# A recurrent layer's group loop written out, and side work of the groups moved to other slots

### What is the reference?

```python
# mixer, per batch row; 48 heads of 64 channels, state 128
xn = rms(x) ; z, xc, B, C, dt = split(xn @ in_proj_w.T)
xc = silu(conv_b + sum(conv_w[:, k] * xp[:, :, k:k + s] for k in range(4)))
dA = exp(A * dt) ; h = dA * h + B[..., :, None] * x[..., None, :]   # per token
y  = einsum('bhnp,bhn->bhp', h, C) + D * x
out = x + (rms(y) * silu(z)) @ out_proj_w.T
# feed-forward: every weight is rounded once
wq = round(tanh(w / (mean(abs(w)) + 1e-8))) * arctanh(mean(abs(w)))
```

### Which lines change?

All twelve groups are written out, so there is no loop and every wait is on a constant. The four pieces move from slots 4, 7, 13, 15 to 4, 4, 7, 15, and the rounding on VectorE from the middle of the slot to its end; pieces are now written to two buffers in turn. The split of the four input weight tiles moves from slots 8, 9, 10, 11 to 8, 11, 12, 12; on VectorE three of the four stand at the end of the slot. The parameters move from slot 10 to 11. Loads, stores and their waits follow.

```diff
--- before.py
+++ after.py
@@ -519,7 +519,7 @@
...
         inv_now = sb("inv_now", [P, 1])
-        piece = sb("piece", [P, PIECE], BF16)
+        piece = sb("piece", [P, 2, PIECE], BF16)
         conv = sb("conv", [P, 2, GT, SEQ])
@@ -553,7 +553,8 @@
...
         par_in = sem("par_in")
-        tanh_done, piece_done, piece_stored = sem("tanh"), sem("piece"), sem("pstored")
+        tanh_done, piece_done = sem("tanh"), sem("piece")
+        piece_stored = [sem(f"pstored{i}") for i in range(2)]
         cum_in, e_in = sem("cum_in"), sem("e_in")
@@ -582,21 +583,19 @@
...
 
-        PIECE_SLOTS = (4, 7, 13, 15)
+        PIECE_SLOTS = (4, 4, 7, 15)
+        PIECE_STAGE = (0, 1, 1, 0)
+        WI_SLOTS = (8, 11, 12, 12)
 
...
 
-        def groups(eng, body):
-
-            for s in range(-4, SLOTS):
-                body(0, s)
-            with eng.Fori(1, GROUPS - 1) as g:
-                for s in range(SLOTS):
+        def groups(body):
+
+            for g in range(GROUPS):
+                for s in range(0 if g else -4, SLOTS if g < GROUPS - 1 else SLOTS + 2):
                     body(g, s)
-            for s in range(SLOTS + 2):
-                body(GROUPS - 1, s)
 
@@ -620,23 +619,28 @@
...
                 elif n < 4:
-                    wait(sp, piece_done, 4, g, n - 1)
+                    wait(sp, piece_done, 4, g, (1, 3)[n - 2])
                 else:
...
 
-                if i >= 2 and not exists(g, SLOTS):
-                    wait(sp, piece_done, 4, g, i - 1)
+                if i < 2:
+                    wait(sp, w_lo_done, 6, g, 4 + i + 1)
+                elif i == 2:
+                    wait(sp, piece_done, 4, g, 2)
+                elif exists(g, SLOTS):
+                    wait(sp, w_lo_done, 6, g, 4 + 5)
                 else:
-                    wait(sp, w_lo_done, 6, g, 4 + i + 1 + (2 if i >= 2 else 0))
-                sp.dma_start(stage[:, i % 2, 0:PIECE], d["w_ffn"][g, :, i * PIECE:(i + 1) * PIECE]
-                             ).then_inc(raw_in[i % 2], 16)
+                    wait(sp, piece_done, 4, g, 1)
+                sp.dma_start(stage[:, PIECE_STAGE[i], 0:PIECE], d["w_ffn"][g, :, i * PIECE:(i + 1) * PIECE]
+                             ).then_inc(raw_in[PIECE_STAGE[i]], 16)
 
...
                 wait(sp, piece_done, 4, g, i + 1)
-                sp.dma_start(d["tern"][g, :, i * PIECE // 2:(i + 1) * PIECE // 2], piece[:, :].bitcast(F32)).then_inc(piece_stored, 16)
+                sp.dma_start(d["tern"][g, :, i * PIECE // 2:(i + 1) * PIECE // 2], piece[:, i % 2, :].bitcast(F32)
+                             ).then_inc(piece_stored[i % 2], 16)
 
@@ -676,19 +680,8 @@
...
 
-                if s == 5:
-                    store_piece(g, 0)
-                if s == 8:
-                    store_piece(g, 1)
-                if s == 14:
-                    store_piece(g, 2)
-                if s == 1 and not (isinstance(g, int) and g == 0):
-                    store_piece(g - 1, 3)
                 if s == SLOTS + 1:
                     store_piece(g, 3)
-                if s == 0:
-                    for n in range(2):
-                        load_weights(g, n, d["w_out"][g, n])
                 if -1 <= s and exists(g, s + 2):
@@ -697,14 +690,26 @@
...
                     load_e(g, s + 1)
-                if s in (2, 3):
-                    load_piece(g, s - 2)
-                if s == 12:
-                    for i in (2, 3):
+                if s == 0:
+                    for n in range(2):
+                        load_weights(g, n, d["w_out"][g, n])
+                    if g > 0:
+                        store_piece(g - 1, 3)
+                if s == 2:
+                    for i in range(2):
                         load_piece(g, i)
-                if s in (6, 8, 9, 10) and exists(g, SLOTS):
-                    j = (6, 8, 9, 10).index(s)
+                if s == 5:
+                    load_piece(g, 2)
+                if s in (5, 8, 9, 11) and exists(g, SLOTS):
+                    j = (5, 8, 9, 11).index(s)
                     load_weights(g, j + 2, d["w_in"][g + 1, j])
+                if s == 5:
+                    for i in range(2):
+                        store_piece(g, i)
+                if s == 8:
+                    store_piece(g, 2)
+                if s == 13:
+                    load_piece(g, 3)
                 if s == 4 and exists(g, SLOTS):
@@ -712,8 +717,9 @@
...
                     sp.dma_start(h_first[:, :, :], d["h_first"][g + 1]).then_inc(h_in, 16)
-            groups(sp, body)
-            sp.wait_ge(piece_stored, 16 * 4 * GROUPS)
+            groups(body)
+            for i in range(2):
+                sp.wait_ge(piece_stored[i], 16 * 2 * GROUPS)
 
@@ -793,16 +799,16 @@
...
                     split_products(p_o[:, :], (y_hi, w_lo, (w_lo_done, 6, g, 6)), begun=True).then_inc(o_done, 1)
-            groups(pe, body)
+            groups(body)
 
...
 
-                if isinstance(g, int) and g < 0:
+                if g < 0:
                     act.wait_ge(raw_in[n % 2], 16 * (n // 2))
                 else:
-                    wait(act, raw_in[n % 2], 5, g, 2 + (n // 2 + 1 if n < 2 else n // 2 + 2), 16)
+                    wait(act, raw_in[n % 2], 5, g, 2 + (1, 1, 3, 4, 4, 5)[n], 16)
                 if n < 2:
@@ -816,10 +822,11 @@
...
 
-                k_th = (2, 2, 5, 5)[i] if exists(g, SLOTS) or i < 2 else 3
-                wait(act, raw_in[i % 2], 5, g, 2 + k_th, 16)
+                k_th = (2, 2, 3, 5 if exists(g, SLOTS) else 3)[i]
+                at = PIECE_STAGE[i]
+                wait(act, raw_in[at], 5, g, 2 + k_th, 16)
                 wait(act, tables_done, 1, g, 1)
-                act.activation(stage[:, i % 2, 0:PIECE], stage[:, i % 2, 0:PIECE], ACT.Tanh, scale=inv_now[:, 0:1]
+                act.activation(stage[:, at, 0:PIECE], stage[:, at, 0:PIECE], ACT.Tanh, scale=inv_now[:, 0:1]
                                ).then_inc(tanh_done, 1)
@@ -858,8 +865,12 @@
...
                     act.activation(sq[:, :, (s - 1) % 2, :], y[:, :, :], ACT.Square).then_inc(sq_done, 1)
-                if s in PIECE_SLOTS:
-                    piece_tanh(g, PIECE_SLOTS.index(s))
+                for n in range(4):
+                    if s == PIECE_SLOTS[n]:
+                        piece_tanh(g, n)
+                for n in (1, 2):
+                    if s == WI_SLOTS[n] and exists(g, SLOTS):
+                        weight_hi(g, n + 2)
                 i, j, is_x = kind(s)
@@ -877,8 +888,9 @@
...
                         weight_hi(g, n)
-                if 8 <= s < 12 and exists(g, SLOTS):
-                    weight_hi(g, s - 6)
+                for n in (0, 3):
+                    if s == WI_SLOTS[n] and exists(g, SLOTS):
+                        weight_hi(g, n + 2)
                 if j in (1, 2) and exists(g, s + 3):
@@ -892,7 +904,7 @@
...
                                    ).then_inc(xtok_done, 1)
-            groups(act, body)
+            groups(body)
 
@@ -931,8 +943,8 @@
...
                 wait(dve, tanh_done, 4, g, i + 1)
-                wait(dve, piece_stored, 4, g, i, 16)
-                dve.tensor_scalar(piece[:, :], stage[:, i % 2, 0:PIECE], MAGIC, -MAGIC, ALU.add, ALU.add
+                wait(dve, piece_stored[i % 2], 2, g, i // 2, 16)
+                dve.tensor_scalar(piece[:, i % 2, :], stage[:, PIECE_STAGE[i], 0:PIECE], MAGIC, -MAGIC, ALU.add, ALU.add
                                   ).then_inc(piece_done, 1)
@@ -990,13 +1002,11 @@
...
                                       ).then_inc(m_done, 1)
-                if 8 <= s < 12 and exists(g, SLOTS):
-                    weight_lo(g, s - 6)
-                if s in PIECE_SLOTS:
-                    round_piece(g, PIECE_SLOTS.index(s))
                 i, q = s // CHUNKS, s % CHUNKS
...
                     add_output(g, s)
+                if s == WI_SLOTS[1] and exists(g, SLOTS):
+                    weight_lo(g, 3)
                 if s == 1:
@@ -1028,15 +1038,21 @@
...
                     add_output(g, s)
+                for n in (0, 2, 3):
+                    if s == WI_SLOTS[n] and exists(g, SLOTS):
+                        weight_lo(g, n + 2)
+                for n in range(4):
+                    if s == PIECE_SLOTS[n]:
+                        round_piece(g, n)
                 if s == 15 and exists(g, SLOTS):
...
                     tables(g + 1)
-                if s == 10 and exists(g, SLOTS):
+                if s == 11 and exists(g, SLOTS):
 
...
                     parameters(g + 1)
-            groups(dve, body)
+            groups(body)
 
@@ -1072,7 +1088,7 @@
...
 
-            groups(pool, body)
+            groups(body)
 
```

### Where does the old version spend its time?

One profiled execution on the slowest core, in us unless ns is written; L12 is line 12 of the kernel. 1 busy time (PEld: TensorE's weight loads), 2 busy tenths in 40 slices (PEclk: granted clock), 3 DMA queues, 4 the chain that ended last, 5 costly groups with the idle time before them and its releaser, 6 DMA issues. The chain is left out here.

```text
span 1627.0 us, 33111 instructions
## 1 busy us (share of the span) xinstructions
PE 1449.0 (89%) x8683; PEld 1049.3 (64%) x8706; DVE 1322.6 (81%) x2761; ACT 1178.8 (72%) x2889; POOL 550.7 (34%) x631
## 2 busy tenths in 40 slices
PE   3567999999999999999999999999999995389997
PEld 1245777776777777777777777777777774144443
DVE  5933698897988978888888888888888885788886
ACT  3642778787778787787887878878778872278886
POOL 5330233333333333333333323333333332145442
PEclk9998999999999999999999999999999997699999
DMA  8612233333333433333343343433434434400000
GB/s 297 224 52 72 98 118 122 123 121 114 111 117 122 121 112 121 116 123 118 117 122 111 120 125 106 128 113 120 123 108 130 123 90 152 190 8 21 26 19 33
DMA packets 103423, 182.62 MB, mean 112 GB/s; under 512 B 18112, under 2 KB 27712, under 8 KB 101504
## 3 DMA queue, kind: packets, MB, share of 16 engines
q1 hardware_dynamic: 102000, 177.06, 34.5%
q0 software_dynamic: 1280, 4.20, 0.8%
HBM read 165.35 MB, written 15.86 MB: 111 GB/s over the span
## 5 line engine op out<-in xcount | busy, mean ns | idle before, releaser
L835 ACT ACTIVATE m_t<-cum_row,cum_col 128x128 f32<-128x128 f32 x768 | 244.2, 391 | 39.5 <-issue 24.9
L727 PE MATMUL p_proj<-x_hi,wi_hi 128*128 128x512 f32 x768 | 238.4, 432 | 27.3 <-DVE conv L977 19.0
L1055 POOL TENSOR_TENSOR g_lo<-gate,g_hi 128x256 fp32r<-128x256 f32 x192 | 148.5, 773 | 224.7 <-issue 175.9
L973 DVE SCALAR_TENSOR_TENSOR conv<-p_proj,half,conv 128x511 f32<-128x511 f32 (+2 forms) x288 | 214.6, 745 | 6.8
L727 PE MATMUL p_proj<-x_lo,wi_hi 128*128 128x512 f32 x768 | 212.8, 399 | 0.0
L727 PE MATMUL p_proj<-x_hi,wi_lo 128*128 128x512 f32 x768 | 211.2, 397 | 0.0
L1049 POOL TENSOR_TENSOR y_acc<-y_acc,sq 128x256 f32<-128x256 f32 x192 | 142.6, 743 | 149.5 <-ACT sq L860 142.0
L727 PEld LDWEIGHTS p_proj<-x_hi,wi_hi 128*128 128x128 f32 x768 | 138.6, 190 | 69.4 <-DVE conv L977 34.1
L1017 DVE TENSOR_TENSOR c_dec<-e_row,c_t 128x512 f32<-128x512 f32 x192 | 137.0, 713 | 52.3 <-DMA e_row<-ecum_scratch 52.0
L1071 POOL TENSOR_TENSOR h_dec<-h_next,e_row 128x256 f32<-128x256 f32 x96 | 86.4, 901 | 257.7 <-DVE h_next L1024 257.7
L727 PEld LDWEIGHTS p_proj<-x_hi,wi_lo 128*128 128x128 f32 x768 | 145.6, 190 | 35.8
(11 more groups left out here) (182 smaller groups left out, 2901.4 us busy)
## 6 DMA issues: line engine op xcount, KB each, us to landing
cum_row<-cum_scratch SPq DMA_DIRECT2D x192, 256.0 KB, 3.2
e_row<-ecum_scratch SPq DMA_DIRECT2D x192, 256.0 KB, 3.4
w_raw<-in_w_ffn SPq DMA_DIRECT2D x12, 1024.0 KB, 8.1
stage<-in_w_in SPq DMA_DIRECT2D x48, 256.0 KB, 3.5
stage<-in_w_ffn SPq DMA_DIRECT2D x48, 256.0 KB, 3.9
stage<-in_w_out SPq DMA_DIRECT2D x24, 256.0 KB, 3.1
tern_scratch<-piece SPq DMA_DIRECT2D x48, 128.0 KB, 1.8
tern<-tern_scratch SPq DMA_DIRECT2D x12, 512.0 KB, 5.8
```

What stands on the lines that cost most here:

```text
L727: last = pe.matmul(out, w[c], x[c], start=(p == 0 and c == 0 and not begun), stop=(p == len(passes) - 1 and c == len(w) - 1 and not more))
L835: ins = act.activation(m_t[:, (s + 1) % 2, h, :], cum_row[:, h, :], ACT.Relu, scale=-1.0, bias=cum_col[:, at, h:h + 1])
L973: dve.scalar_tensor_tensor(out=cv[:, back:], in0=p_proj[j % 2][:, 0:SEQ - back], scalar=half[:, 6 * j + tap:6 * j + tap + 1], in1=cv[:, ba ...
L1055: pool.tensor_tensor(g_lo[:, (s - 1) % 2, :, :], gate[:, :, :], g_hi[:, (s - 1) % 2, :, :], ALU.subtract).then_inc(glo_done, 1)
```

### How long did it take before?

| what | value |
|---|---|
| time, median of 3 runs | 1627.0 us (1625.66 to 1634.25) |
| the profiled execution | 1628.78 us, span 1627.0 us |
| TensorE matmul busy | 1449.0 us (89%) |
| VectorE busy | 1322.6 us (81%) |
| ScalarE busy | 1178.8 us (72%) |
| GpSimd busy | 550.7 us (34%) |
| granted TensorE clock, mean | 0.976 |

### Faster or slower?

The edit saved 1.7% of the run time.

The changed kernel takes 1601.28 us (median of 4 runs, 1600.13 to 1601.82) where the kernel before takes 1626.69 us (median of 4 runs): the ratio is 0.9833, 95% interval 0.9803 to 0.9863.

The account below looks back on a forecast made before the run. TensorE was taken to set the pace, so only its idle time could be won. From 1627 us, 17 us for written-out groups and 7 us for moved side work came off, giving 1603 us, range 1593 to 1616 us.

Parts of the forecast that it names:

- the groups written out: At the passage to the next pass: nine returns saved at about 1.9 us each give 17 us.
- the moved side work: Low halves, a piece and parameters leave slots 9, 10 and 13: 0.7 us a group, over ten groups 7 us.
- TensorE sets the pace, and only its idle time can be won: Steady mixer: TensorE busy 96.26 of 100 us, so at most 3.7 us in 100, some 37 us over ten groups.
- the price of a return: Passage to the next pass: TensorE loses about 1.9 us a return; by the idle alone 1.6 to 2.7 us.
- The strongest way to slower: Straight code meets code-fetch stops more often, two a group, each costing TensorE 1.9 us: 1639 us; slower had chance 0.05.
- the wait of 2.0 us on VectorE for the high half: VectorE stands 2.0 us a group in mid-slot for wi_hi; that wait goes to a slot's end.
- the pairs in slots 4 and 12: Doubled work fits slots where VectorE has no taps, but may put 1 us or 2 us back in all.

### Why the sum was right and two of its terms were not

The forecast was 1603 us, and 1601.28 us was measured. It was made of 17 us for the groups written out and 7 us for the moved side work. The first is about 32 us and the second is a loss of about 5 us. That their sum came out within 2 us is luck: two errors of opposite sign cancelled.

**TensorE sets the pace, and only its idle time can be won.** Right. From 371 to 1171 us TensorE idled 28.7 us before and 7.6 us after, and 7.5 us with the groups written out and nothing moved. VectorE's busy time in the same stretch was 688.2, 727.7 and 705.8 us.

**The main cause is the loop's return, and it was under-sized.** With all groups written out and nothing else changed the kernel took 1597.15 us against 1628.83 us (ratio 0.9805, 0.9782 to 0.9829). At each return ScalarE stood still for 2.6 to 3.1 us and VectorE for 2.8 to 3.3 us. TensorE's visible wait for ScalarE's x_dec was only 1.63 us, and the prediction priced a return at 1.9 us. But VectorE came out of the stop late and stayed late: TensorE lost 1.7 us in slot 0, 0.5 in slot 1, and 1.0 in slot 2. Its waits for the convolution's taps, which VectorE adds, fell from 13.7 to 4.9 us in eight passes once the returns were gone. Slots 0 to 3 took 27.5 us with a return ahead of them and 24.4 us in the written-out kernel, 3.1 us a return and 28 us for nine. The trace of the kernel before already held this: group 1, the loop's first pass, has no return ahead of it and took 97.1 us, groups 2 to 10 took 99.5 to 100.6. The step that failed is the price of a return, 1.9 us where 3.1 were measured. It was taken from windows of 100 us: 614 matmuls against 601, and idle time as it was recorded there. Matmuls differ in length, and the count in such a window swings by 17 in the changed kernel with the pace nearly unchanged. The time from one slot to the same slot of the next group has no such error.

**What the stop is.** An engine stands still at a return while the code of the pass's top is brought in. With the loop kept, but the return announced to each engine at the top of a pass, the stops vanished, 90 packets of instruction fetch vanished with them (119 on that queue before, 29 after), and the kernel took 1607.04 us against 1628.83 us. Nothing was fetched earlier in their place: between 400 and 1200 us the kernel before fetched 81 packets of code and this one none. What the engines do with the announcement is not shown. Waits on register values are not the cause: with two groups in a pass the groups without a return took 97.2 to 97.7 us on such waits, against 96.9 us with constants. The Trainium skill, "Runtime: NRT & Kernel Launch", section "Instruction fetch mechanics", states that code is fetched ahead only in sequence and that a taken branch to a target outside the window forces a fetch; by that, the trace agrees, with 2.1 to 3.5 us a stop over the runs with a loop. The same section of the Trainium skill gives TensorE a larger instruction memory, 2048 instructions to the 512 of most others. In this kernel TensorE runs about 1,200 matmuls and weight loads in 100 us; it had no stop with one group a pass, and stopped 3.4 us at most with two groups a pass, about 2,400, which fits. For the two others the size alone does not settle it: from 671 to 771 us the trace of the kernel before has 401 instructions of ScalarE and 380 of VectorE, waits and register work included, and both stopped.

**Why longer passes make a return dearer.** With two groups in a pass a return costs 4.4 us and not 3.1. TensorE then stops too, about 3 us, and behind each of the four stops its granted clock was lower: 0.66, 0.83, 0.83 and 0.66 over the 10 us from 464, 665, 863 and 1061 us, where it was 1.00 at returns of the kernel before. That is a part of the time at the lower level of 1.2 GHz; the first four matmuls behind the first stop took 2.07 us where they take 1.27 us in the written-out kernel. By these shares (34, 17, 17 and 34% of 10 us) the clock takes about 2.5 us a return, an estimate; part of it falls into time in which TensorE would have waited for the others anyway, and how the 4.4 us divide is not shown.

**The strongest way to slower did not come.** It had straight code meeting more such stops where TensorE has no lead. The changed kernel fetched 149 packets of code against 143, and from 466 to 1250 us the longest idle time without a visible cause was 0.7 us on TensorE's weight loads and 0.3 us on ScalarE and VectorE (on GpSimd, which has slack, 4.6 us where it was 5.9 before): code that runs straight on was fetched in time.

**The moved side work was forecast to gain 7 us and loses.** With all the moves and the loop kept the kernel took 1634.98 us against 1628.83 us (ratio 1.003, 1.0013 to 1.0047). Two steps failed. First, the wait of 2.0 us on VectorE for the high half was counted as a cost that a place at the slot's end would save. It saved nothing: with all groups written out and the low halves put at the slots' ends the wait vanished, the ratio to the kernel before was 0.9802 where it was 0.9805 without that, and slots 10 and 11 stayed at 13.2 us. The 0.7 us a group that was forecast did appear in slots 10 and 11 of the changed kernel, where side work had left slots 9 and 10. Second, the pairs in slots 4 and 12 were said to fit in, since VectorE has no taps there, and were priced at 1 or 2 us in all; they took about 0.6 us a group, some 6 us. The next slots have taps, and what VectorE carries over delays them. The timeline of the changed kernel in slots 12 to 14:

```profile
638.25 1.93 DVE L919 TENSOR_TENSOR wi_lo<-stage,wi_hi 128x512 fp32r<-128x512 f32 x2
...
640.43 2.31 DVE L985 SCALAR_TENSOR_TENSOR conv<-p_proj,half,conv 128x511 f32<-128x511 f32 x3
642.78 0.16 DVE L989 TENSOR_TENSOR conv<-conv,head_in 128x3 f32<-128x3 f32 x1
643.08 1.18 PE L733 MATMUL p_proj<-x_hi,wi_hi 128*128 128x512 f32 x4
...
649.22 0.35 DVE L989 TENSOR_TENSOR conv<-conv,head_in 128x3 f32<-128x3 f32 x1
649.72 1.17 PE L733 MATMUL p_proj<-x_hi,wi_hi 128*128 128x512 f32 x4
```

Both projections of the lower half start right behind VectorE's last operation on the taps (642.94 to 643.08, 649.57 to 649.72). In written-out code slots 10 and 11 gained 0.7 us a group and slots 4 to 7, 13 and 14 gave back 0.6: the work was shifted, and it also became dearer. In the loop the moves raised VectorE's busy time from 1322.6 to 1352.2 us for the same instructions: a rounding took 538 ns instead of 419, a gate 471 instead of 422. Why is open. The group takes 96.9 us with and without the moves in written-out code, and 100.4 and 100.0 us in the loop.

**What stays open.** In straight code the moves cost 4 to 7 us in time, but the mixer of the profiled runs is nearly as long with them (1182.0 and 1184.2 us) as without (1181.4 and 1182.0 us). Their cost is thus clear in the loop alone. Part of the difference lies behind the mixer, where the code is the same, and there TensorE's clock says more than the moves do. In the 40 us in which TensorE sets in again behind its pause the granted clock was 0.85 to 0.87 in five profiles, and what lies behind the mixer took 261 to 263 us; in three it was 0.91, 0.94 and 0.96, and it took 259, 258 and 256 us. Two of the five had no moves at all (the kernel before and the one with the announced return, 261 us each). Why the clock came back later in some profiles is not shown. Which part of the loss of the moves comes from the second piece buffer, the order of loads or VectorE's longer instructions was not tried.

### What carries over to other kernels?

Price a stop by the time from one slot to the same slot of the next pass, and compare with a pass that has none; the wait that is seen at the stop is only its first part, and the engine that came out late charges the rest in the slots behind it. Work moved off a crowded slot helped here only as much as the slots behind its new place lost. Do not count a wait in mid-slot on an engine with slack as a cost before the engine that sets the pace is seen to wait for it. Where two terms of a forecast can err in opposite ways, run each part alone, even when the sum came out.

### What did the runs show of the hardware?

- A loop's return stopped ScalarE and VectorE for 2.6 to 3.3 us in the kernel before (2.1 to 3.5 us over the runs with a loop), with about ten packets of code fetched a pass (90 for nine returns), about half of them around the return. Announcing the return at the top of the pass removed both and left a stop of 2.17 us on ScalarE once, at the exit.
- TensorE had no such stop with one group of about 1,200 matmuls and weight loads in the pass, and had one of about 3 us with two groups in it. Behind it the granted clock fell to 0.66 or 0.83 over 10 us, and fewer, longer passes paid 4.4 us a return instead of 3.1. The four returns still cost less than nine: 1616.95 us against 1628.83 us.
- Waits on register values cost TensorE at most 0.5 us a group: 97.2 to 97.7 us against 96.9 us, and kernels with constants alone differ by as much (96.9 to 97.4 us).
